# A third group's front inside the rope attention, one instead of two between the feed-forward's row tiles

## What was changed

FRONTS goes from 2 to 3: the plan of the attention now holds the fronts of groups 3, 2 and 1 (the third may begin after the step before the last), and the search runs again with them. In the feed-forward the front of the second group is taken out, and the one that is left (FIRST = FRONTS, the last group) stays where the first one was. GpSimd adds the bias to a group's rows without a wait for its normalization if that group's front lies in the attention, so now for three groups.

```diff
-FRONTS = 2
+FRONTS = 3
...
-        FIRST, SECOND = FRONTS, FRONTS + 1
+        FIRST = FRONTS
...
             @block.tensor
...
                     if i == 2:
                         feed.turn(pe, FIRST, ROWS)
-                    if i == 3:
-                        pe.wait_ge(feed.sem["mod"], KD * SECOND)
-                        feed.lift(pe, SECOND, ROWS)
-                    if i == 4:
-                        feed.project(pe, SECOND, ROWS)
-                    if i == 6:
-                        feed.turn(pe, SECOND, ROWS)
...
             @block.scalar
...
                     if i == 1:
                         feed.take_root(a, FIRST)
-                    if i == 5:
-                        feed.take_root(a, SECOND)
...
             @block.vector
...
                     if i == 2:
                         feed.modulate(v, FIRST, ROWS)
-                    if i == 3:
-                        feed.take_lifted(v, SECOND, ROWS)
-                    if i == 4:
-                        feed.residual(v, SECOND, ROWS)
-                    if i == 5:
-                        feed.invert(v, SECOND)
-                        feed.normalize(v, SECOND)
-                    if i == 6:
-                        feed.modulate(v, SECOND, ROWS)
```

## What the kernel has to compute

```python
x = L0_attn_x
h = _layernorm(x, axis=-1) * (1 + ca) + sa
x = x + ga * _L0_attn_ref(h, wq, wk, wv, wo)      # 16 heads of 16, rope, causal, softmax, @ wo
h = _layernorm(x, axis=-1) * (1 + cb) + sb
x = x + gb * _L0_ffn_ref(h, ...)
...
# _L0_ffn_ref
h = silu(feat @ rw1.T + rb1)
logits = (h @ rw2.T + rb2)[:, :16] + gates[None, :]
topv, topi = top_k(logits, 2)
coeff = zeros.at[rows, topi].set(softmax(topv))
base = x @ W.T + bias
xa = einsum('ni,eri->ner', x, A)
out = base + einsum('ner,eor->no', xa * coeff[:, :, None], B)
# then layer 1: decay attention with 16 heads of 128, ternary feed-forward
```

## Baseline

| | us |
|---|---|
| median of 3 runs | 1470.86 |
| lowest, highest | 1467.09, 1483.21 |
| the profiled execution's time | 1479.27 |
| its span | 1477.5 |
| granted clock of TensorE, mean | 0.975 |

### Profiler output for the unedited kernel

How to read it: one execution, slowest core, us unless ns; L and a number is a source line. 1 busy time by engine, 2 the same in 40 slices (tenths; PEclk the granted TensorE clock), 3 DMA queues, 4 the chain that set the end, 5 groups by cost and what they waited for, 6 DMA issues and landing times. The chain is left out here.

```text
span 1477.5 us, 27022 instructions
## 1 busy us (share of the span) xinstructions
PE 1390.7 (94%) x10502; PEld 1044.9 (71%) x10502; DVE 944.0 (64%) x1569; ACT 749.7 (51%) x1449; POOL 429.8 (29%) x380
## 2 busy tenths in 40 slices
PE   3789999999999989789999999999999999999998
PEld 1455444444444545558899998999899898999887
DVE  5789888978888667653535354453665747546564
ACT  1123578868778852334544545354453534433564
POOL 3200001011100111203625436063551625434343
PEclk8899999989999999989999999999999999999999
DMA  4144100201100001020000101001120110202000
GB/s 179 57 162 141 50 2 25 64 2 44 46 1 2 3 23 39 0 93 1 8 33 16 51 15 51 4 19 44 30 65 16 37 44 30 61 1 86 29 29 30
DMA packets 32403, 60.38 MB, mean 41 GB/s; under 512 B 6291, under 2 KB 16788, under 8 KB 30228
## 3 DMA queue, kind: packets, MB, share of 16 engines
q1 hardware_dynamic: 32276, 58.64, 12.1%
HBM read 42.63 MB, written 15.73 MB: 39 GB/s over the span
## 5 line engine op out<-in xcount | busy, mean ns | idle before, releaser
L962 DVE TENSOR_REDUCE ra_pm<-psum 128x2 f32<-128x1024 f32 (+3 forms) x320 | 325.1, 1061 | 53.2 <-PE psum L1043 28.3
L1019 ACT ACTIVATE ra_prob<-psum 128x512 f32<-128x512 f32 (+3 forms) x640 | 298.5, 538 | 100.1 <-PE psum L1073 94.6
L1091 PE MATMUL psum<-ra_prob,vg 128*32 128x256 f32 (+2 forms) x2176 | 166.2, 394 | 0.5 <-POOL ra_prob L942 0.5
L96 PE MATMUL psum<-h1h,ahead_wh 128*128 128x512 f32 x384 | 160.7, 418 | 5.4 <-PEq L72 4.8
L1043 PE MATMUL psum<-kst,qst 48*128 48x512 f32 (+3 forms) x882 | 155.0, 407 | 4.2 <-DVE ra_pm L962 3.1
L98 PE MATMUL psum<-h1h,ahead_wl 128*128 128x512 f32 x384 | 151.4, 394 | 0.0
L97 PE MATMUL psum<-h1l,ahead_wh 128*128 128x512 f32 x384 | 150.4, 392 | 0.0
L1073 PE MATMUL psum<-qst,kst 50*128 50x512 f32 (+3 forms) x640 | 130.2, 426 | 4.1 <-ACT ra_prob L1019 1.7
L1043 PEld LDWEIGHTS psum<-kst,qst 48*128 48x128 f32 x882 | 77.1, 187 | 76.0 <-DVE ra_pm L962 34.2
L2108 DVE TENSOR_TENSOR x<-x,psum 128x512 f32<-128x512 f32 x56 | 38.3, 686 | 130.8 <-PE psum L98 130.7
L2008 POOL TENSOR_TENSOR da_ssum<-da_ssum,fe_upd 128x512 f32<-128x512 f32 x64 | 84.8, 1324 | 125.6 <-ACT fe_upd L1761 125.6
(11 more groups left out here) (247 smaller groups left out, 3104.5 us busy)
## 6 DMA issues: line engine op xcount, KB each, us to landing
qk_parts<-part SPq DMA_DIRECT2D x16, 512.0 KB, 4.8
ahead_raw<-in_wpair SPq DMA_DIRECT2D x8, 1024.0 KB, 5.6
kst<-qk_parts SPq DMA_DIRECT2D x96, 64.0 KB, 2.3
qst<-qk_parts SPq DMA_DIRECT2D x96, 64.0 KB, 2.3
mod_wm<-in_wmod SPq DMA_DIRECT2D x2, 1536.0 KB, 7.8
ternary<-da_tout SPq DMA_DIRECT2D x24, 128.0 KB, 1.9
fe_wo<-in_wo SPq DMA_DIRECT2D x9, 256.0 KB, 3.0
x<-in_x SPq DMA_DIRECT2D x1, 2048.0 KB, 13.7
```

The source lines that it names most:

```text
L96: nc.tensor.matmul(out, a[0], b[0], start=start, stop=False)
L962: nc.vector.tensor_reduce(pm[:, s % 2, t, 2 * pr:2 * pr + 2, p], bank.whole[:, banks[0]:banks[0] + 2, 0:w], AX.X, ALU.max).then_inc(sem["r ...
L1019: nc.scalar.activation(prob[:, b % NB, h, off:GN], bank[entry[-1][h % 2]][:, off:GN], ACT.Exp, scale=float(DK) ** -0.5).then_inc(sem["exp" ...
L1091: last = nc.tensor.matmul(AV[h * VW:(h + 1) * VW, on], vg[:, gi % 2, kb, h, :], prob[:, b % NB, h, on], start=(kb == 0), stop=(kb == GT * ...
```

## Measured

Slower: a run takes 0.75% more time than it did.

The changed kernel took 1483.03 us (median of 19 runs, 1478.92 to 1485.58), the kernel before beside it 1468.79 us (19 runs, 1462.89 to 1483.29). The ratio is 1.0075, with a 95% interval of 1.0053 to 1.0096: slower by about 11 us. The means are 10.8 us apart and the medians 14.2, as four of the 19 executions of the kernel before took over 1478 us and raise its mean.

What follows compares the result with a forecast made beforehand. Both changed places were taken to lie on the path, since stages end in barriers, the front being a PE-DVE chain. Attention's end +11.5 and feed-forward -5.5 make +6 us on 1470.9: 1477 us, range 1467 to 1488.

Steps and rivals of the forecast that it cites:

- the largest term of the sum: Attention's end: the third front ends at 561 instead of 546.8 us, +14, taken as +11.5 us after planning.
- A front alone takes 17 us, nearly all one chain: Third front at attention's end: 19.2 us when interleaved, estimated 17 us alone, nearly all one chain between PE and DVE.
- The attention ends 11.5 us later: Attention's end: front started at 544 ends at 561 us, +14; planner pulls the step before the last ahead, so +11.5.
- The stage before ended at 546.8 us: Attention's end before the change: last normalization at 546.8 us, the third front's heads normalized at 543.9 us.
- The feed-forward gives 7 us back, and loses 2 to the third bias addition: Feed-forward: row tile's turn at 606.3 us comes 7 us earlier; third GpSimd addition costs first tile 2 us; net -5.5.
- The normalization that met a GpSimd addition: Feed-forward: the 3.4 us normalization no longer meets a GpSimd addition, giving 2 of the 7 us.
- The idle PE may run at the lower clock: Attention's longer tail: idle PE may get the lower clock; with a poor order, up to 10 us more. No separate chance.
- A poor new order may add up to 10 us, or a good one end the front only 4 us later: Attention's order: poor, with lower clock, up to 10 us more; tighter, +4 us with feed-forward -8, near 1467. No separate chance.

## Looking back

### Why the prediction was right in direction and short in size

The prediction gave 1477 us with a range of 1467 to 1488, within 1% and rather slower. The measured time is 1483 us against 1469 for the kernel before, inside the range, slower by 0.75% (ratio 1.0075, interval 1.0053 to 1.0096). The forecast rise of 6 us was about half of the measured 11, and under half of the 14 us between the medians. The mechanism was right; that the time still fell into the range is owed to the range's width of 21 us, as the largest term of the sum was short by 6 us.

**The main cause.** The third front makes a serial tail behind the attention. (A front is the work on one group of rows between attention and feed-forward: transpose, project, residual, layer norm, transpose back, modulate.) It can start only when the attention's step before the last is normalized, and from 537.5 to 556.4 us it is one chain from PE to DVE and back, 18.9 us, of which only 0.2 us lie ahead of the end of the last normalization of heads. So the feed-forward starts at 557.4 us, and at 539.8 in a second trace of the kernel before: 17.6 us later. It gives back 3.6 us up to its eighth row tile, where the part that was taken out ends, which leaves 14.0 us. The unchanged tiles behind it took 48.7 us, 51.4 in the second trace of before and 48.6 in its first, so the 2.7 us between the first two are not put down to the change; with them the next stage starts 11.3 us later (661.0 against 649.6).

**What shows it.** With the new order of the attention but without the third front in it the kernel took 1469.6 us, 13.4 less than the changed kernel, and as much as the kernel before (ratio 0.9983, interval 0.9954 to 1.0012). With the old order and the third front put behind its end it took 1480.9 us (ratio 1.0062, interval 1.0039 to 1.0084). So the front's work at that place is the cost, and the order of the rest is not. With the Newton steps, by which DVE takes the root in the layer norm, left out for the third front alone, the tail from the last normalization of heads to the stage's end fell from 18.7 to 16.3 us, by as much as the steps took: they lie on the chain. In the whole time these 2.4 us do not show (1482.3 us, 0.7 less than the changed kernel).

**Step by step.**

- *A front alone takes 17 us, nearly all one chain.* Right in kind, and 1.9 us short: it took 18.9 us. About 0.9 us of that is a wait for DVE, which first modulated the second front (1.53 us), so that the copies began 1.7 us behind the first transpose, and in the front inside the attention of before 0.8. Another 0.9 us is the clock, as the last eight transposes ran at half of it (1.94 us instead of 1.06). With PE kept busy the front took 18.0 us.
- *The attention ends 11.5 us later.* This is the step that failed, by its size: it was 17.6 us. The estimate took +14 from rows that showed 2.9 us between the last two normalizations of heads, during which the front could already run, and took 2.5 off because the search that orders the attention might pull the step before the last ahead. It did not: that step was normalized at 537.1 us, and at 535.9 in the second trace of before. In the new order the heads' last two normalizations stand 0.6 us apart (536.67 and 537.29), since the former waits on DVE behind the Newton steps and the normalization of the second front. So the front began 1.3 us before the time at which the last normalization ended in before (538.8), where the estimate had counted on 5.5; that is 4.2 us of the miss, and the front's greater length is the other 1.9. With the third front put behind the old order, where the last two normalizations stay 2.9 us apart, its first 2.0 us lay beside the last step, and the tail was 17.1 us.
- *The stage before ended at 546.8 us.* It did in that one trace, where TensorE was granted the lower of its two clocks (1.2 GHz instead of 2.4) for parts of two stretches, near 310 and 415 us, with PE busy 93 to 100% (a share that the lower clock itself raises, as each matmul takes longer). In a second trace of the same program it had the full clock there, and the last normalization of heads ended at 538.8. A comparison of the first trace with the changed kernel's gives equal spans (1477.5 and 1477.1 us) and would tell that the change costs nothing.
- *The feed-forward gives 7 us back, and loses 2 to the third bias addition.* Both mechanisms were right; the net was smaller. The first row tile's turn comes 1.5 us later, as the comparison behind the cast took 2.38 us instead of 0.29 beside the third addition on GpSimd; with that addition moved away it took 0.29 us again and the turn came 2.1 us earlier. The eighth tile's turn comes 3.6 us earlier, net, where the two terms make 5 (the sum has -5.5, a slip of 0.5). With the third addition moved away the eighth tile's turn came 6.5 us earlier than in before (51.9 us behind the stage's start against 58.3), so by these traces the gain is near the 7 forecast, and the addition costs 2.9 us and not 2. The whole kernel took 1482.1 us then, which does not tell it from the changed one. The normalization that met a GpSimd addition fell from 3.42 to 1.38 us as forecast. Beside the additions on GpSimd some DVE operations that read and write only SBUF stretch to the end of the GpSimd operation (cast, comparison, normalization); the search for each row's maxima (MAX8, 0.41 us for four) and for their places (0.17 us each) does not, and neither do those that read PSUM (0.42 us for the scaling of a tile). The Trainium skill, GPSIMD Engine Reference, Specifications, says that GpSimd shares its SBUF interfaces with VectorE and that they contend where DVE runs in a two-port mode or has two SBUF inputs. For the comparison, which has two SBUF inputs, the trace agrees (2.38 us beside an addition, 0.29 alone); in which mode the cast and the normalization ran no trace shows.
- *The idle PE may run at the lower clock.* It did: the granted clock fell to 0.50 by 550 us, after PE had been idle since 544.4 us. The Trainium skill, TensorE: Matmul & The Clock Gate, "What's actually happening", has the clock gate follow how busy PE has been lately, and this stretch agrees. But the lower clock is not what the loss comes from: with PE kept busy by matmuls of no use the clock stayed at 1.00 there, the tail got 0.9 us shorter, the feed-forward 1.2 us longer, and the kernel took 1484.6 us.
- *A poor new order may add up to 10 us, or a good one end the front only 4 us later.* Neither came: the new order without the third front cost nothing that shows (ratio 0.9983), and with it the feed-forward started 17.6 us later.

**What stays open.** Why the same program is granted the lower clock in the attention in one execution and not in another was not found. It goes with the kernel's scatter: of 30 executions of the kernel before, the five that took 1478.8 to 1483.4 us had a mean granted clock of 0.967 to 0.969, and the nine below 1468 us one of 0.981 to 0.983. The decay attention, unchanged, lasted 727.5 us in the changed kernel's trace and 732.1 in the second trace of before, so that these two traces' spans are only 6.7 us apart. The other traces have 727.9 us (the new order without the third front) to 733.9 us (the first trace of before), and those with the third front 730.1 to 732.0. So this looks like scatter and no effect of the change; its source was not found.

### What to carry to other kernels

Before work is moved into the stage ahead, ask when its last input is made there and what independent work is still left behind that moment. A chain of 19 us that starts with nearly the stage's last result ended the stage 18 us later, however idle the engines were on average, while at the old place it stood between other work, and taking it out gave back 3.6 us, or 6.5 without the third bias addition. Read a stage's end from two executions, or look at the granted clock of the stage, before it is put into a sum.

### What the hardware showed beside it

- TensorE's clock fell in a stretch where PE was nearly always busy: PE busy 9.72 of 10 us with a granted clock of 0.62, and 9.79 of 10 us with 1.00 in another execution of the same program. From 304 to 308 us, at whose end it fell, PE was busy 3.30 us, and 3.29 in the execution that kept the full clock, so the busy share does not tell the two apart here. The two stretches moved the attention's end by 8 us of 540.
- Some DVE operations that meet a GpSimd operation last until the latter is done, however small they are: a cast of 8 elements for each partition took 2.31 us, and 0.17 us where GpSimd was idle.
